# Mixing and items in one block, one receptance moved beside the gathers, key products 256 columns wide

**Trace summary.** One profiled execution on the slowest core, in us unless ns is written; L12 is line 12 of the kernel. 1 busy time (PEld: TensorE's weight loads), 2 busy tenths in 40 slices (PEclk: granted clock), 3 DMA queues, 4 the chain that ended last, 5 costly groups with the idle time before them and its releaser, 6 DMA issues. The chain is left out here.

```text
span 10325.4 us, 674747 instructions
## 1 busy us (share of the span) xinstructions
PE 9761.2 (95%) x306889; PEld 8386.8 (81%) x306895; DVE 5856.7 (57%) x30429; ACT 3395.6 (33%) x18203; POOL 346.6 (3%) x999
## 2 busy tenths in 40 slices
PE   6888789999999889999999889999999889999999
PEld 4555589999999789999999779999999767777777
DVE  3444346666666446666666446666666435555555
ACT  2333223333333223333333223333333212222222
POOL 0000000000000000000000000000000000000000
PEclk9999999999999999999999999999999989999999
DMA  2101350000000350000000440000000440000000
GB/s 95 37 29 37 131 219 5 5 5 5 5 5 5 146 196 5 5 5 5 5 5 5 161 181 5 5 5 5 5 5 5 180 166 10 8 8 8 8 8 11
DMA packets 107473, 448.97 MB, mean 43 GB/s; under 512 B 14962, under 2 KB 64114, under 8 KB 79827
## 3 DMA queue, kind: packets, MB, share of 16 engines
q1 hardware_dynamic: 70994, 379.08, 9.4%
q10 hardware_dynamic: 28672, 12.60, 0.4%
q0 software_dynamic: 5120, 16.78, 0.4%
HBM read 360.11 MB, written 48.30 MB: 40 GB/s over the span
## 5 line engine op out<-in xcount | busy, mean ns | idle before, releaser
L181 PE MATMUL bank<-weights,h_gru 128*2 128x128 f32 x131072 | 4104.2, 273 | 36.9 <-DVE h_gru L835 17.4
L181 PEld LDWEIGHTS bank<-weights,h_gru 128*2 128x2 f32 x131072 | 3387.9, 106 | 614.0 <-DVE h_gru L835 409.1
L181 PE MATMUL bank<-weights,h_leaky 128*2 128x128 f32 (+1 forms) x65536 | 2342.6, 273 | 199.5 <-ACT h_leaky L712 181.7
L181 PE MATMUL bank<-weights,rh_run 128*2 128x128 f32 (+1 forms) x65536 | 2311.1, 273 | 6.3 <-issue 4.2
L181 PEld LDWEIGHTS bank<-weights,h_leaky 128*2 128x2 f32 (+1 forms) x65536 | 1863.8, 97 | 543.2 <-ACT h_leaky L712 468.3
L181 PEld LDWEIGHTS bank<-weights,rh_run 128*2 128x2 f32 (+1 forms) x65536 | 1793.5, 97 | 158.2 <-DVE rh_run L814 72.2
L811 DVE STREAM_TRANSPOSE r_t_run<-bank 128x32 f32<-128x32 f32 (+1 forms) x4096 | 781.0, 229 | 848.5 <-PE bank L181 827.8
L696 ACT ACTIVATE cand_and_keep_run<-h_t_run 128x2 f32<-128x2 f32 (+1 forms) x4096 | 772.4, 208 | 1332.3 <-DVE h_t_run L832 1332.3
L685 ACT ACTIVATE gate_r_run<-r_t_run 128x2 f32<-128x2 f32 (+1 forms) x4096 | 762.2, 206 | 1071.1 <-DVE r_t_run L811 1049.4
L832 DVE STREAM_TRANSPOSE h_t_run<-bank 128x32 f32<-128x32 f32 (+1 forms) x4096 | 781.2, 229 | 481.6 <-PE bank L181 425.4
L688 ACT ACTIVATE zero_and_z_run<-z_t_run 128x2 f32<-128x2 f32 (+1 forms) x4096 | 628.2, 200 | 1283.0 <-DVE z_t_run L816 1283.0
(11 more groups left out here) (159 smaller groups left out, 4541.7 us busy)
## 6 DMA issues: line engine op xcount, KB each, us to landing
weights<-in_w_key SPq DMA_DIRECT2D x64, 2048.0 KB, 11.9
weights<-in_w_value SPq DMA_DIRECT2D x64, 2048.0 KB, 13.2
ada_w_run<-in_w SPq DMA_DIRECT2D x16, 1024.0 KB
xin_run<-expert_in SPq DMA_DIRECT2D x256, 48.0 KB, 10.2
expert_out<-yo_run ACTq DMA_DIRECT2D x256, 48.0 KB, 6.8
weights<-in_wg SPq DMA_DIRECT2D x12, 1024.0 KB, 16.2
weights<-in_ug SPq DMA_DIRECT2D x12, 1024.0 KB, 22.0
expert_in<-zeros_run SPq DMA_DIRECT2D x16, 576.0 KB
```

The costliest lines, as they stand in the source:

```text
L181: last = pe.matmul(bank[32 * j:32 * j + m, 0:P], states[:, q - chunks.start, :], w[:, q, j * P:(j + 1) * P], start=False, stop=(q == KC - ...
```

**Starting point.**

| what | value |
|---|---|
| median of three runs | 10327.94 us (10316.53 to 10334.97) |
| the profiled execution | 10327.11 us, its span 10325.4 us |
| TensorE matmuls busy | 9761.2 us (95% of the span), 306889 instructions |
| TensorE weight loads busy | 8386.8 us (81%) |
| VectorE / ScalarE / GpSimd busy | 5856.7 / 3395.6 / 346.6 us |
| key products, line 1037 | 12288 instructions, 362.0 us, 277 ns each |
| mean granted TensorE clock | 0.984 of full speed |
| DMA | 448.97 MB, 43 GB/s over the span |

**Reference program.**

```python
xprev = jnp.concatenate([shift_state[:, None, :], x[:, :-1]], axis=1)
dxprev = xprev - x
xk = x + dxprev * time_maa_k
xr = x + dxprev * time_maa_r
e_idx = token_ids.reshape(N) * 5099 % E
...
slot = jnp.where(keep, e_idx * C + pos, E * C)
buf = jnp.zeros((E * C + 1, D)).at[slot].set(xk.reshape(N, D))
expert_in = buf[:E * C].reshape(E, C, D)
h = jnp.square(jax.nn.relu(jnp.einsum('ecd,edf->ecf', expert_in, w_key)))
expert_out = jnp.einsum('ecf,efd->ecd', h, w_value)
out_pad = jnp.concatenate([expert_out.reshape(E * C, D), zeros], axis=0)
y = out_pad[slot].reshape(B, T, D)
r = jax.nn.sigmoid(jnp.einsum('btd,ed->bte', xr, w_recept))
return r * y
```

**Patch.**

- `experts` has one block in place of two. The mixing is written out for both chunks, ahead of the item loops of each engine. Its tiles and those of the items lie over each other in one tile, `shared`, so the first load of an item's rows waits until both chunks are mixed and scattered.
- Only the first chunk's receptance is made in `experts`, its second half behind the second chunk's transposes. The second chunk's is made in `combine`: two of its four column blocks ahead of the transposes of the first chunk's gathered rows, two ahead of those of the second's. For this `xr` of both chunks and the gate's weights are kept through `combine`; the second gate overwrites the first chunk's `xr`.
- A key product writes 256 columns per matmul (one group of 32 slots by a quarter of the 1024 features) and not 128. The two halves of an item are no longer the two halves of the features, but the first two groups of 32 slots and the third. The value weights are laid out to match, and the square is made in place.

```diff
+FQ = F // NG
+GROUPS = (range(0, 2), range(2, NGT))
...
+def part_of(t, h):
+
+    return t[:, GROUPS[h].start:GROUPS[h].stop].rearrange("p g t -> p (g t)")
+
+
+def experts(nc, k, dram, m, recept, xr, wr):
...
+        shared = sb("shared", [P, 3 * KC * TOKC])
+        taken = 0
+
+        def piece(pattern, **axes):
+            nonlocal taken
+            size = 1
+            for n in axes.values():
+                size *= n
+            taken += size
+            return shared[:, taken - size:taken].rearrange(pattern, **axes)
+
+        dx = piece("p (t c b) -> p t c b", t=TC, c=KC, b=B)
+        xk = piece("p (c b t) -> p c b t", c=KC, b=B, t=TC)
+        rows = piece("p (n d) -> p n d", n=TPC, d=D)
+
+        taken = 0
+        xin = [piece("p (g c) -> p g c", g=NGT, c=P) for _ in range(2)]
+        xt = [piece("p (g q r) -> p g q r", g=NGT, q=KC, r=32) for _ in range(2)]
+        rel = [piece("p (g t) -> p g t", g=NGT, t=FQ) for _ in range(2)]
+        hid = [piece("p (g f r) -> p g f r", g=NGT, f=FC, r=32) for _ in range(2)]
+        yo = [piece("p (g c) -> p g c", g=NGT, c=P) for _ in range(2)]
...
+                sp.dma_start(maa[:], dram["maa"]).then_inc(maa_in, 16)
+                sp.dma_start(wr[:], dram["w_recept"]).then_inc(recept_in, 16)
+                for s in range(2):
+                    sp.dma_start(key[s][:], dram["w_key"][s]).then_inc(key_in[s], 16)
+                    sp.dma_start(val[s][:], dram["w_value"][s]).then_inc(val_in[s], 16)
...
+                sp.wait_ge(xr_mixed, CM)
+                sp.wait_ge(k.scattered, 16 * TPC * CM * (m + 1))
                 load_x(0, 0)
                 load_x(1, 1)
...
+                def rows_of(c):
+                    pe.wait_ge(mixed, c + 1)
+                    for n in range(TPC):
+                        if c > 0:
+                            pe.wait_ge(rows_ready, (c - 1) * TPC + n + 1)
+                        for o in range(KC):
+                            last = pe.transpose(k.banks[n][:, o * P:(o + 1) * P], xk[:, o, n // TH, (n % TH) * P:(n % TH + 1) * P], k.ident[:])
+                        last.then_inc(rows_t, 1)
+
+                rows_of(0)
+                pe.wait_ge(recept_in, 16)
+                pe.wait_ge(xr_mixed, 1)
+                for o in range(KC):
+                    if o == KC // 2:
+                        rows_of(1)
+                    receptance(pe, k.banks[4 + o], wr, xr[0], o).then_inc(r_ps, 1)
                 less = pairs_less_two(pe)
+                pe.wait_ge(rows_ready, CM * TPC)
...
-                        for g in range(NGT):
+                        for g in GROUPS[h]:
                             for q in range(KC):
                                 for j in range(NG):
-                                    last = pe.matmul(k.banks[2 * s + h][32 * j:32 * j + 32, g * P:(g + 1) * P], xt[s][:, g, q, :],
-                                                     key[s][:, q, h * 512 + j * P:h * 512 + (j + 1) * P],
+                                    last = pe.matmul(k.banks[2 * s + h][32 * j:32 * j + 32, (g % 2) * FQ:(g % 2 + 1) * FQ], xt[s][:, g, q, :],
+                                                     key[s][:, q, j * FQ:(j + 1) * FQ],
                                                      start=(q == 0), stop=(q == KC - 1), tile_position=(0, 32 * j), skip_group_check=True)
                         last.then_inc(key_ps, 1)
...
-                    pe.wait_ge(hid_ready, item * FH + FH)
+                    pe.wait_ge(hid_ready, item * FH + 3 * FH)
                     pe.wait_ge(yo_ready, item + 1)
                     for g in range(NGT):
-                        for h in range(FH):
-                            for q in range(KC):
-                                for j in range(NG):
-                                    last = pe.matmul(k.banks[4 + s][32 * j:32 * j + 32, g * P:(g + 1) * P], hid[s][:, h, g, q, :],
-                                                     val[s][:, h * KC + q, j * P:(j + 1) * P], start=(h == 0 and q == 0),
-                                                     stop=(h == FH - 1 and q == KC - 1), tile_position=(0, 32 * j), skip_group_check=True)
+                        for f in range(FC):
+                            for j in range(NG):
+                                last = pe.matmul(k.banks[4 + s][32 * j:32 * j + 32, g * P:(g + 1) * P], hid[s][:, g, f, :],
+                                                 val[s][:, f, j * P:(j + 1) * P], start=(f == 0),
+                                                 stop=(f == FC - 1), tile_position=(0, 32 * j), skip_group_check=True)
...
                 keys(0, 0, 16)
+                pe.wait_ge(r_ready, KC)
...
+            @block.gpsimd
+            def _(pool):
+                for c in range(CM):
+                    pool.wait_ge(idx_ready, c + 1)
+                    for n in range(TPC):
+                        wait_alone(k, pool, rows_ready, c * TPC + n + 1)
+                        pool.indirect_dma_start(out=dram["expert_in"][:, :], out_offset=bass.IndirectOffsetOnAxis(ap=put[c][n][:, 0:1], axis=0),
+                                                in_=rows[:, n, :], in_offset=None).then_inc(k.scattered, 16)
+                    wait_alone(k, pool, k.scattered, 16 * TPC * (m * CM + c + 1))
+                    pool.sem_inc(rows_free, 1)
...
+                def rows_of(c):
+                    if c > 0:
+                        act.wait_ge(rows_free, c)
+                    for n in range(TPC):
+                        act.wait_ge(rows_t, c * TPC + n + 1)
+                        act.activation(rows[:, n, :], k.banks[n][:, :], ACT.Copy).then_inc(rows_ready, 1)
+
+                rows_of(0)
+                for o in range(KC):
+                    if o == KC // 2:
+                        rows_of(1)
+                    act.wait_ge(r_ps, o + 1)
+                    act.activation(recept[0][:, o].rearrange("p t b -> p (t b)"), k.banks[4 + o][:, :], ACT.Sigmoid).then_inc(r_ready, 1)
...
+                        act.activation(part_of(rel[s], h), k.banks[2 * s + h][:, 0:len(GROUPS[h]) * FQ], ACT.Relu).then_inc(rel_ready, 1)
...
+                dve.wait_ge(maa_in, 16)
+                for c in range(CM):
+                    n0 = (m * CM + c) * TH
+                    now = chunk_steps(k.A, m * CM + c)
+                    dve.tensor_copy(k.before[:, bass.ds((m * CM + c + 1) * S, S)], k.A[:, bass.ds((m * CM + c + 1) * (TC * S), S)]).then_inc(shifted, 1)
+                    minus_previous(dve, dx, k, now, m * CM + c).then_inc(shifted, 1)
+                    dve.wait_ge(shifted, 2 * c + 2)
+                    if c > 0:
+                        dve.wait_ge(rows_t, c * TPC)
+                    for o in range(KC):
+                        last = dve.scalar_tensor_tensor(xk[:, o].rearrange("p b t -> p t b"), dx[:, :, o, :], maa[:, 0, o:o + 1],
+                                                 now[:, :, o, :], ALU.mult, ALU.add)
+                    last.then_inc(mixed, 1)
+                    for n in range(TPC):
+                        last = dve.tensor_copy(put[c][n][:], k.put[:, bass.ds(n0 + (n // TH) * (NT // B) + n % TH, 1)])
+                    last.then_inc(idx_ready, 1)
+                    for o in range(KC):
+                        last = dve.scalar_tensor_tensor(xr[c][:, o].rearrange("p (t b) -> p t b", b=B), dx[:, :, o, :], maa[:, 1, o:o + 1],
+                                                        now[:, :, o, :], ALU.mult, ALU.add)
+                    last.then_inc(xr_mixed, 1)
+                    dve.wait_ge(xr_mixed, c + 1)
+                less = pairs_less_two(dve)
...
+                def turn_hidden(item, s):
+                    for h in range(FH):
+                        dve.wait_ge(rel_ready, item * FH + h + 1 + 2 * FH)
+                        dve.tensor_tensor(part_of(rel[s], h), part_of(rel[s], h), part_of(rel[s], h), ALU.mult).then_inc(sq_made, 1)
+                        dve.wait_ge(sq_made, item * FH + h + 1)
+                        if h == 0:
+                            dve.wait_ge(val_ps, item + 1)
+                        dve.transpose(hid[s][:, GROUPS[h].start:GROUPS[h].stop].rearrange("p g f r -> p (g f r)"), part_of(rel[s], h)).then_inc(hid_ready, 1)
...
+                        dve.wait_ge(r_ready, KC)
+                    dve.tensor_tensor(ry[:, n], recept[i][:, :, h * P:(h + 1) * P, b],
...
         @block.tensor
         def _(pe):
             for i in range(CM):
+                for o in range(i * (KC // CM), (i + 1) * (KC // CM)):
+                    receptance(pe, k.banks[4 + o], wr, xr[1], o).then_inc(r_ps, 1)
                 for n in range(TPC):
                     pe.wait_ge(k.gathered[i][n], 16 * m + 16)
+                    if i > 0:
+                        pe.wait_ge(r_ready, n + 1)
                     for o in range(KC):
                         last = pe.transpose(k.banks[i * TPC + n][:, o * P:(o + 1) * P], y[i][:, n, o * P:(o + 1) * P], k.ident[:])
```

(66 more changed lines are left out.)

1 line of the change is left out of this document (removed).

**Predicted.** The prediction took TensorE and the DMA engines as full in the items, with receptance holding the first load ahead of them. Per mixture -11 + 4 = -7 us, -28 us for four, plus 1 or 2 from key products: 10298 us, range 10278 to 10318.

**Outcome.** New time over old: 0.9944, so faster.

The changed kernel took 10265.24 us, the median of five runs (10254.41 to 10283.03), against 10322.35 us for five of the kernel before: a ratio of 0.9944, with a 95% interval of 0.9934 to 0.9955. That is 57 us less.

The account below looks back on a forecast made before the run.

Parts of the forecast that it names:

- two of three terms: Per mixture: -11 us ahead of the items, nothing to 1 us from key products, +4 us in combine.
- Ahead of the items: Before the first load of rows: with the second chunk's receptance gone, it waits for the scatters, 11 us off the path.
- In the items: Item stage: streaming limits key products, so wider ones gain nothing to 1 us; the stage moves forward as a whole.
- In combine: Receptance's first half fits the first gather's wait; the second, about 7 us, delays the last multiply-adds; end 4 us later.
- The way to the other side: Combine: half clock, both receptance halves 14 us, end 12 us later, keys slowed too; about 10340 us; chance of slower 0.06.
- The sum for a mixture: Whole mixture: -11 + 4 = -7 us, -28 us for four, with 1 or 2 us more from key products.

**Why the prediction was wrong.**

The forecast was 10298 us in a range of 10278 to 10318; 10265.24 us was measured. The direction was right and two of three terms had about the right size; the step that failed is the one on the items.

**The main cause of the 57 us** is that the first load of the items' rows leaves 34.6 us after a mixture begins, and not 46.9: 12.3 us sooner in each of four mixtures, about 49 us. The second cause is that the items themselves are 9.3 us shorter, 37 us in all. Combine costs 17 us of this again, the seams between the stages bring 3 us, and in the execution that was profiled the recurrences took 11 us more.

Before, a block boundary held the load until the second chunk's receptance (15.58 us of matmuls) and its sigmoids were done. Those began late, because VectorE waited for the scatters to free the rows buffer before it mixed their input (8.58 us of waiting, ended by GpSimd at 3507.62). From the kernel before, that mixing and the last sigmoid, with the load at 3528.12:

```profile
3508.07 2.73 DVE L914 SCALAR_TENSOR_TENSOR xr_run<-dx_run,maa_run,acts 128x512 f32<-128x512 f32 x4
...
3526.56 0.60 ACT L949 ACTIVATE recept_run<-bank 128x512 f32 x1 [2.84 <-PE bank L935]
```

Now only the scatters hold the load. Two runs divide the 12.3 us. In the single block, with the second receptance back ahead of the items, the load still left at 35.5 us, and the kernel stood at 0.9932 of the kernel before; so moving the receptance gave only 0.9 us of it. With the load then also held until the last sigmoid, as the block boundary had held it, it left at 40.4 us, and the mixture grew from 260.3 to 267.0 us, ratio 0.9950; so letting the load go ahead of the sigmoids gave 4.9 us. The other 6.5 us (46.9 to 40.4) come from the earlier mixing and receptance in the single block: the second receptance's input was mixed from about 16.5 us on and not from 26.9. That last share is read from the traces; no run took the earlier mixing away by itself.

- *Ahead of the items: without the second receptance in front the load waits for the scatters alone and leaves about 11 us sooner.* Right in size: 12.3 us, and 12.5 us where VectorE turns the first loaded rows. The load leaves 2.7 us after the last scatter is issued, where the forecast allowed about 4. But the reason given was the move of the receptance to combine, and with it moved back nearly all of the gain was still there (35.5 us against 46.9); what was needed was the order inside the single block.
- *In the items: wider key products stream as long as before, so they are worth nothing to 1 us, and the stage only moves forward.* This failed. The first half is true, a key product at full rate took 5.47 us before and 5.45 us after, and the middle of the stage runs at the same pace (129.9 and 130.2 us for twelve items). But the stage got shorter by 9.3 us per mixture at its two ends: 6.6 us up to the second output and 2.9 us behind the fourteenth. There TensorE had idle time for which the profile shows no wait ("issue"), 40.9 us over the span before and 13.9 after, in the first pass through the item loop and behind its end. With the wide key products alone put into the kernel before, it took 0.9982 of its time (0.9971 to 0.9992) and the items 183.4 us in place of 190.0. With the width alone undone in the changed kernel, the first mixture's items took 186.9 us in place of 181.8, and the way to the second output 42.3 us in place of 33.4 in the mean of all four. (Its whole time, 1.0119 of the kernel before, is no measure of the width: the later mixtures fetched their loop again in the middle.) So the wide products are shown to shorten the items, by 6.5 of the 9.3 us. The other 2.8 us, which belong to the rest of the change or to the spread between runs, are not settled.
- That the idle time is a wait for instructions is an inference, and not all of the effect: with only a quarter of the weight bytes loaded, and all 128-column instructions in place, the issue idle time fell from 40.9 to 18.8 us and the items took 177.5 us. With the receptance back ahead of the items it was 26.6 us, twice that of the changed kernel, and the items were as short (180.4 and 180.8 us).
- The signs were in the profile before. The forecast read 27 ns per instruction from a steady stretch and took it for the whole stage, while the key products' idle time has 27.4 us of "issue" and the value products' 13.5, and in the mixture that was read the first two outputs came 17.0 us apart where later ones took 10.5.
- *In combine: the receptance that comes back ends it 4 us later.* Right: 29.0 us against 24.7. The first half of the receptance hides behind the first gather but for about half a microsecond; the second half and its sigmoids hold VectorE back for 3.52 us. With the receptance back ahead of the items combine took 25.0 us. So this part of the change costs about 4 us in combine and gives 1.1 us at the first key product (38.7 us, and 39.8 without it); whether it is a loss as a whole the times don't separate (0.9944 and 0.9932, intervals overlapping).
- *The way to the other side: the lower clock through both halves of the receptance in combine, 14 us for each.* It happened in part: the first half took 10.04 us at a granted clock of 0.70, between the two levels as a mean, the second 7.03 us at 1.00, the full one.
- The sum for a mixture was -7 us and is -18.3: -12.5 ahead of the items, -9.3 in them, +4.3 in combine, -0.8 at the seams. For the 11 us more in the recurrences of the one profiled execution the runs show no reason; five runs of the changed kernel spread over 29 us.

**What to carry to other kernels.**

When a stage has a steady pace, look also at its first and last passes by themselves, and ask what ended the idle time there: "issue" idle on an engine with thousands of small instructions is a cost that fewer, larger instructions can take away, although the work streams no faster. A barrier between a stage of mixing and a stage of work costs what ends last before it, even where the next stage needs none of that; here the load left 12.3 us sooner, 6.5 of it because the work in front began sooner in a single block and 4.9 because the load no longer waited for it. Moving that work away altogether gave 0.9 us.

**What the runs showed of the hardware.**

TensorE can stand idle on code in which a steady pass has no gap, and it costs more than the gap. In the first pass of the item loop of the kernel before the gaps were 2.0 to 2.4 us each in the second mixture. The value products behind two of them took 7.11 and 7.17 us, otherwise 5.45, with a mean granted clock of 0.81 (3547 to 3556 us) and 0.83 (3562 to 3572 us). Packets of an instruction queue were moved there (5 from 3545 to 3570 us) and none from 3600 to 3625 us, where nothing stood still. With a quarter of the weight bytes on the DMA engines the issue idle time fell from 40.9 to 18.8 us. So, as an inference from these two, TensorE waits there for instructions, and their packets and the weight loads stand in each other's way, but not for all of it.

Packets of the larger of the two instruction queues had 16.4 KB each (37.00 MB in 2258 packets, in the profile before). The Trainium skill, page "Runtime: NRT & Kernel Launch", section "Instruction fetch mechanics", has blocks of 16 KiB, which the trace agrees with. The same section of the Trainium skill says that TensorE's instruction memory takes 128 KiB, and that a taken branch out of a window of two blocks stalls for a fetch. Here the measurement differs from the window of two blocks: by the 256 instructions to a block of that section of the Trainium skill the loop of the kernel before is six blocks long (an estimate from that figure and the 1536 matmul and weight-load instructions of a pass), and its steady stretch moved no instruction packet at all. That the memory takes 128 KiB no run here shows.

A loop whose steady passes moved no instruction packet in one kernel was fetched again in another with as many instructions a pass: with key products of 128 columns in the single block, the items went from 186.9 us in the first mixture to 240 us in the others, with single idle times of 7.1 us, and 6 packets of the larger instruction queue were moved from 3632 to 3662 us, in the middle of the loop. The width of the key products that was worth 21 us in the kernel before was thus worth 1.8% in the single block (0.9944 with it, 1.0119 without, each against the kernel before as it ran beside). What decides between the two cases stays open.
